# Householder tridiagonalisation: columns carried at a free scale, with the norm, the pivot and the product vector formed in another order

**Profiler page.** How to read it: one execution, slowest core, us unless ns; L and a number is a source line. 1 busy time by engine, 2 the same in 40 slices (tenths; PEclk the granted TensorE clock), 3 DMA queues, 4 the chain that set the end, 5 groups by cost and what they waited for, 6 DMA issues and landing times.

```text
span 649.9 us, 11386 instructions; the slowest of 8 cores (648.5 to 649.9 us)
## 1 busy us (share of the span) xinstructions
PE 438.5 (67%) x2454; PEld 340.9 (52%) x2454; DVE 546.3 (84%) x3565; ACT 298.5 (46%) x942; POOL 213.9 (33%) x712
## 2 busy tenths in 40 slices
PE   1888888877776655544257673670036999999993
PEld 1766666655554433322257563550024788888871
DVE  2888888888888888888898998999973789999982
ACT  0344443444444444444467571221002677778873
POOL 6343444333333333333324330001001134444443
PEclk9999999999999999999996585555556999999997
DMA  6900000000000000000000000000000001001112
GB/s 100 213 3 1 2 1 2 1 2 1 2 1 2 2 1 2 1 2 1 2 1 2 1 2 0 2 1 1 0 1 1 0 2 30 25 25 30 31 46 62
DMA packets 7108, 9.74 MB, mean 15 GB/s; under 512 B 2317, under 2 KB 2949, under 8 KB 7039
## 3 DMA queue, kind: packets, MB, share of 16 engines
q1 hardware_dynamic: 7039, 9.01, 5.9%
HBM read 5.07 MB, written 3.93 MB: 14 GB/s over the span
## 4 chain that ended last, share of the span: by engine, by line
DVE 46%; PE 28%; ACT 10%; POOL 8%; issue 8%; POOLq 0%; DVEq 0%; ACTq 0%
PE bank L1184 10%; DVE inv_pivots L549 7%; DVE Qt L553 5%; DVE refl L381 4%; PE bank L1189 4%; PE bank L1190 3%; PE bank L1191 3%; ACT reflect_cols L1035 3%; POOL A L944 3%; DVE reflect_cols L437 3%; ACT reflect_cols L1028 2%; ACT urow_outer L1017 2%; DVE u_norm L381 2%; DVE piv L634 2%; PE bank L1225 2%
## 5 line engine op out<-in xcount | busy, mean ns | idle before, releaser
L1028 ACT ACTIVATE reflect_cols<-reflect_cols 119x1 f32<-119x1 f32 (+58 forms) x118 | 23.9, 203 | 126.5 <-DVE reflect_cols L437 126.5
L1035 ACT ACTIVATE reflect_cols<-reflect_cols,deltaI 118x1 f32<-118x1 f32 (+58 forms) x118 | 45.6, 386 | 56.3 <-DVE reflect_cols L458 56.3
L1184 PE MATMUL bank<-refl,hident 119*119 119x1 f32 (+58 forms) x236 | 42.7, 249 | 35.0 <-POOL refl L948 35.0
L549 DVE RECIPROCAL inv_pivots<-Qt 120x14 f32<-120x14 f32 x354 | 60.7, 213 | 0.3
L944 POOL TENSOR_TENSOR A<-A,urow_outer 118x118 f32<-118x118 f32 (+58 forms) x118 | 36.0, 305 | 66.1 <-ACT urow_outer L1017 66.1
L1184 PE MATMUL bank<-refl,reflect_cols 119*119 119x2 f32 (+58 forms) x236 | 42.9, 250 | 21.9 <-DVE reflect_cols L452 20.1
L1184 PEld LDWEIGHTS bank<-refl,hident 119*119 119x119 f32 (+58 forms) x236 | 32.6, 193 | 45.2 <-POOL refl L948 45.1
L941 POOL TENSOR_TENSOR mcol<-reflect_cols 118x1 f32<-118x1 f32 (+58 forms) x118 | 21.8, 185 | 104.9 <-DVE reflect_cols L480 102.6
L1184 PEld LDWEIGHTS bank<-refl,reflect_cols 119*119 119x119 f32 (+58 forms) x236 | 32.6, 193 | 42.9 <-DVE reflect_cols L452 42.8
L1184 PE MATMUL bank<-refl 119*119 119x5 f32 (+58 forms) x236 | 43.1, 253 | 15.9 <-DVE refl L381 14.7
L1184 PEld LDWEIGHTS bank<-refl 119*119 119x119 f32 (+58 forms) x236 | 32.6, 193 | 34.3 <-DVE refl L381 32.7
(11 more groups left out here) (418 smaller groups left out, 1455.5 us busy)
## 6 DMA issues: line engine op xcount, KB each, us to landing
x_all<-in_x_dram SPq DMA_DIRECT2D x4, 960.0 KB, 16.9
out_dram<-o SPq DMA_DIRECT2D x16, 240.0 KB, 2.5
w_s<-in_L_gnn_W_dram SPq DMA_DIRECT2D x2, 256.0 KB
b_s<-in_L_gnn_b_dram SPq DMA_DIRECT2D x1, 240.0 KB
wo_s<-in_L_gnn_wo_w_dram SPq DMA_DIRECT2D x1, 60.0 KB
gwb<-in_L_gnn_g_w_dram SPq DMA_DIRECT2D x1, 60.0 KB
phb<-in_L_gnn_ph_w_dram SPq DMA_DIRECT2D x1, 60.0 KB
thb<-in_L_gnn_th_w_dram SPq DMA_DIRECT2D x1, 60.0 KB
```

Of the source, the lines that this page charges most:

```text
L549: step(dve.reciprocal(inv_pivots[:, s, :], Qt[:, i - 1, s, :]))
L1028: act.activation(reflect_cols[0:n, INV_ROOT:INV_ROOT + 1], reflect_cols[0:n, INV_S:INV_S + 1], ACT.Sqrt).then_inc(root_ready, 1)
L1035: act.activation(reflect_cols[0:r, P1:P1 + 1], reflect_cols[0:r, V_COL:V_COL + 1], ACT.Identity, scale=reflect_cols[0:r, INV_NORM:INV_NORM ...
L1184: return te.matmul(dst, lhsT, rhs, start=True, stop=True)
```

**Timings so far.**

| | us |
|---|---|
| time, median of 3 runs (651.43 to 652.22) | 651.93 |
| the profiled execution, its own time | 651.63 |
| its span on the slowest core | 649.9 |
| first and last norm reciprocal (line 437, 118 of them) | 15.5 and 309.2 |
| VectorE busy | 546.3 (84%) |
| TensorE matmuls busy | 438.5 (67%) |
| ScalarE busy | 298.5 (46%) |
| GpSimd busy | 213.9 (33%) |

**Reference program.**

```python
degv = A.sum(axis=0) + A.sum(axis=1) - jnp.diagonal(A)
Ln = dinv[:, None] * (jnp.diag(degv) - A) * dinv[None, :]      # dinv = degv ** -0.5
_, U = jnp.linalg.eigh(Ln)                                     # 120 x 120
agg = jnp.einsum('vn,bvd->bnd', U, h)                          # h = relu(layernorm(x))
...                                                            # W1, W2, attention, batch norm -> z
out = jnp.einsum('nv,bvd->bnd', U, z) + z
```

**Patch.** A step's column is now carried in a scale that is put right later: the product vector is multiplied by the inverse root at once, `proj` is multiplied by the root, `scale_back` keeps the factor of each step, and the off-diagonal entries are multiplied by it once at the end. The doubled norm (`two_root`) is formed first and the pivot is added from PSUM. ScalarE no longer multiplies the product vector by `INV_NORM` (`P1`); it negates it and adds the guard as soon as it is there, and writes `U_BESIDE` after the reflector. The last correction `M2` becomes two operands of the reduction, `GAP_COL` and `D_COL`. The old diagonal comes from a transpose in place of a matmul. Not shown: the declarations of tiles and semaphores (`refl` has 9 planes in place of 7, `scale_back` is new, `p1_ready` is replaced by `guarded`, `beside_ready` and `scale_ready`) and `CONSTS`, which is one higher.

```diff
@@ -54,9 +54,8 @@
     (ROW_SUM, COLUMN_SUM, OWN_WEIGHT, BOTH_SUMS, DEGREE, DEGREE_INV_ROOT, BN_VAR_EPS, BN_INV_STD, BN_SCALE,
      BN_SHIFTED, Z_SQUARED, Z_INV_NORM, LOW_END, BELOW, CHOSEN, LAMBDA, SMALLEST, MINUS_LAMBDA,
      FIRST_SIGN, FIRST_HEAVIER, HEAVIER_SIGN, SIGN, COLUMNS) = range(23)
-    (HALF_SIGN, INV_S, SIGNED_HALF_S, INV_ROOT, ROOT, DCOL, INV_U1, INV_NORM, P1, UV_S, V_COL, HALF_GAP, GAP_PART,
-     CHANGE) = range(14)
-    M2, U_BESIDE, U_HAT, COLUMN_A, A_COLUMN, UNIT, ZERO = range(7)
+    (HALF_SIGN, INV_S, INV_ROOT, ROOT, TWO_ROOT, INV_U1, INV_NORM, V_COL, V_GUARDED, SHARE, GAP, CHANGE) = range(12)
+    GAP_COL, D_COL, U_BESIDE, U_HAT, U_AGAIN, COLUMN_A, A_COLUMN, UNIT, ZERO = range(9)
 
     ctx = ExitStack()
     with ctx:
@@ -426,12 +428,12 @@
 
 
 
-                c, r = n - 1, n - 1
-                dots, pairs, s_ = bank[1][0:n, 0:3], bank[1][0:n, 3:5], bank[1][0:n, 1:2]
-                zcol, proj, half_diagonal = bank[0][0:n, 0:1], bank[2][0:n, 0:2], bank[3][0:r, 0:1]
-                (sign, inv_s, signed_half_s, inv_root, root, dcol, inv_u1, inv_norm, p1, uv_s, vcol, half_gap, gap_part,
+                r = n - 1
+                dots, pairs, s_ = bank[1][0:n, 0:4], bank[1][0:n, 4:6], bank[1][0:n, 2:3]
+                zcol, proj, old_diagonal = bank[0][0:n, 0:1], bank[2][0:n, 0:2], bank[3][0:r, n - 1:n]
+                (sign, inv_s, inv_root, root, two_root, inv_u1, inv_norm, vcol, guard, share, gap_,
                  change) = (reflect_cols[0:n, i:i + 1] for i in range(CHANGE + 1))
-                pre, am = pair_scratch[0:n, :], refl[0:r, COLUMN_A, n - 1:n]
+                am = refl[0:r, COLUMN_A, n - 1:n]
 
                 dve.wait_ge(dots_done, k + 1)
                 dve.reciprocal(inv_s, s_).then_inc(inv_s_ready, 1)
@@ -439,48 +441,49 @@
                 signed = here()
                 if k:
                     dve.wait_ge(dve_steps, mark['second', k - 1])
-                step(ttr(scratch[0:n, 0:3], refl[0:n, M2:U_HAT + 1, n - 1], dots, change))
+                    dve.wait_ge(beside_ready, k)
+                step(ttr(scratch[0:n, 0:4], refl[0:n, GAP_COL:U_HAT + 1, n - 1], dots, change))
                 changed = here()
-                dve.wait_ge(dve_steps, signed)
-                step(dve.tensor_tensor(signed_half_s, s_, sign, op=ALU.mult))
-                scaled = here()
 
                 dve.wait_ge(root_ready, k + 1)
                 step(dve.reciprocal(root, inv_root))
+                rooted = here()
                 dve.wait_ge(z_done, k + 1)
                 dve.wait_ge(dve_steps, changed)
-                dve.tensor_tensor(vcol, change, zcol, op=ALU.add).then_inc(v_ready, 1)
-                dve.wait_ge(dve_steps, scaled)
-                step(stt(pre, inv_root.broadcast_to([n, 2]), signed_half_s, pairs, ALU.mult, ALU.add))
+                stt(vcol, zcol, change, inv_root, ALU.add, ALU.mult).then_inc(v_ready, 1)
+                dve.wait_ge(dve_steps, rooted)
+                step(stt(two_root, inv_root, s_, root, ALU.mult, ALU.add))
+                dve.wait_ge(dve_steps, signed)
                 dve.wait_ge(dve_steps, here())
-                step(stt(u1_norm[0:n, k, :], root.broadcast_to([n, 2]), sign, pre, ALU.mult, ALU.add))
+                step(stt(u1_norm[0:n, k, :], two_root.broadcast_to([n, 2]), sign, pairs, ALU.mult, ALU.add))
                 dve.wait_ge(dve_steps, here())
                 dve.reciprocal(reflect_cols[0:n, INV_U1:INV_NORM + 1], u1_norm[0:n, k, :]).then_inc(inv_u1_ready, 1)
 
                 dve.wait_ge(proj_done, k + 1)
                 dve.wait_ge(inv_s_ready, k + 1)
-                step(dve.tensor_tensor(Db[0:n, k + 1:k + 2], proj[:, 0:1], inv_s, op=ALU.mult))
+                step(stt(Db[0:n, k + 1:k + 2], inv_s, proj[:, 0:1], root, ALU.mult, ALU.mult))
                 measured = here()
                 dve.wait_ge(inv_u1_ready, k + 1)
-                dve.tensor_tensor(refl[0:r, U_BESIDE:U_HAT + 1, r - 1], am.broadcast_to([r, 2]), inv_u1[0:r].broadcast_to([r, 2]),
+                dve.tensor_tensor(refl[0:r, U_HAT:U_AGAIN + 1, r - 1], am.broadcast_to([r, 2]), inv_u1[0:r].broadcast_to([r, 2]),
                                   op=ALU.mult).then_inc(u_ready, 1)
+                step(stt(share, inv_norm, proj[:, 0:1], proj[:, 1:2], ALU.mult, ALU.add))
+                shared = here()
+                dve.tensor_tensor(scale_back[0:n, k + 1:k + 2], inv_norm, root, op=ALU.mult).then_inc(scale_ready, 1)
+                dve.wait_ge(guarded, k + 1)
+                dve.wait_ge(u_ready, k + 1)
+                dve.wait_ge(dve_steps, shared)
+                stt(refl[0:r, COLUMN_A, r - 1:r], refl[0:r, U_HAT, r - 1:r], share[0:r], guard[0:r], ALU.mult, ALU.add).then_inc(a_ready, 1)
+
+                dve.wait_ge(old_diagonal_done, k + 1)
                 dve.wait_ge(dve_steps, measured)
-                step(stt(uv_s, inv_norm, proj[:, 1:2], Db[0:n, k + 1:k + 2], ALU.mult, ALU.add))
-                dve.wait_ge(p1_ready, k + 1)
-                dve.wait_ge(u_ready, k + 1)
-                dve.wait_ge(dve_steps, here())
-                stt(refl[0:r, COLUMN_A, r - 1:r], refl[0:r, U_HAT, r - 1:r], uv_s[0:r], p1[0:r], ALU.mult, ALU.subtract).then_inc(a_ready, 1)
-
-                dve.wait_ge(old_diagonal_done, k + 1)
-                step(stt(half_gap[0:r], Db[0:r, k + 1:k + 2], 0.5, half_diagonal, ALU.mult, ALU.add))
+                step(dve.tensor_scalar(gap_[0:r], Db[0:r, k + 1:k + 2], old_diagonal, -1.0, ALU.add, ALU.mult))
                 halved = here()
                 dve.wait_ge(a_ready, k + 2)
-                step(dve.tensor_tensor(dcol[0:r], refl[0:r, COLUMN_A, r - 1:r], refl[0:r, A_COLUMN, r - 1:r], op=ALU.add))
+                dve.wait_ge(scale_ready, k + 1)
+                step(stt(refl[0:r, D_COL, r - 1:r], refl[0:r, COLUMN_A, r - 1:r], scale_back[0:r, k + 1:k + 2],
+                         refl[0:r, A_COLUMN, r - 1:r], ALU.mult, ALU.add))
                 dve.wait_ge(dve_steps, halved)
-                step(dve.tensor_tensor(gap_part[0:r], refl[0:r, U_HAT, r - 1:r], half_gap[0:r], op=ALU.mult))
-                mark['parts', k] = here()
-                dve.wait_ge(dve_steps, here())
-                step(stt(refl[0:r, M2, r - 1:r], gap_part[0:r], -2.0, dcol[0:r], ALU.mult, ALU.add))
+                step(dve.tensor_tensor(refl[0:r, GAP_COL, r - 1:r], refl[0:r, U_HAT, r - 1:r], gap_[0:r], op=ALU.mult))
                 mark['second', k] = here()
 
             for k in range(STEPS):
@@ -488,7 +491,8 @@
 
             step(dve.tensor_copy(V[:, :], refl[:, U_HAT, 0:STEPS][:, ::-1]))
             mark['reflectors'] = here()
-            step(dve.tensor_scalar(u1_norm[0:1, STEPS, 1:2], refl[0:1, COLUMN_A, 0:1], -1.0, None, ALU.mult))
+            link(dve.tensor_scalar(u1_norm[0:1, STEPS, 1:2], refl[0:1, COLUMN_A, 0:1], -1.0, None, ALU.mult))
+            step(dve.tensor_tensor(u1_norm[0:1, 0:STEPS + 1, 1], u1_norm[0:1, 0:STEPS + 1, 1], scale_back[0:1, :], op=ALU.mult))
             dve.wait_ge(A_ready, STEPS + 1)
             step(dve.tensor_copy(Db[0:1, N - 1:N], A[0:1, 0:1]))
             mark['tridiagonal'] = here()
@@ -900,6 +904,7 @@
                 pool.memset(dst[:, :], value).then_inc(const0, 1)
             pool.memset(refl[:, :, :], 0.0).then_inc(const0, 1)
             pool.memset(u1_norm[:, :, :], 0.0).then_inc(const0, 1)
+            pool.memset(scale_back[:, :], 1.0).then_inc(const, 1)
             pool.wait_ge(const0, 10)
 
             pool.affine_select(out=ident[:, :], in_=ident[:, :], compare_op=ALU.not_equal, fill=1.0,
@@ -937,9 +942,9 @@
             for k in range(STEPS + 1):
                 n = N - 1 - k
                 if k:
-                    pool.wait_ge(dve_steps, mark['parts', k - 1])
-                    pool.tensor_tensor(out=mcol[0:n, :], in0=reflect_cols[0:n, GAP_PART:GAP_PART + 1],
-                                       in1=reflect_cols[0:n, DCOL:DCOL + 1], op=ALU.subtract).then_inc(nm_ready, 1)
+                    pool.wait_ge(dve_steps, mark['second', k - 1])
+                    pool.tensor_scalar(mcol[0:n, :], refl[0:n, GAP_COL, n - 1:n], -0.5, refl[0:n, D_COL, n - 1:n],
+                                       ALU.mult, ALU.subtract).then_inc(nm_ready, 1)
                     pool.wait_ge(urow_outer_ready, k)
                     pool.tensor_tensor(out=A1[0:n, 0:n], in0=A[0:n, 0:n], in1=urow_outer[0:n, 0:n], op=ALU.subtract).then_inc(A1_ready, 1)
                     pool.wait_ge(mrow_outer_ready, k)
@@ -1031,9 +1036,12 @@
                     mrow_product(k, n)
 
                 act.wait_ge(v_ready, k + 1)
-                act.wait_ge(inv_u1_ready, k + 1)
-                act.activation(reflect_cols[0:r, P1:P1 + 1], reflect_cols[0:r, V_COL:V_COL + 1], ACT.Identity,
-                               scale=reflect_cols[0:r, INV_NORM:INV_NORM + 1], bias=deltaI[0:r, r - 1:r]).then_inc(p1_ready, 1)
```

(19 more changed lines are left out.)

**After the run.** Change in run time: +2.0%.

The changed kernel took 665.14 us (median of 4 runs, 664.56 to 665.40) against 651.97 us of the kernel before on the same chip: ratio 1.0202, 95% interval 1.0188 to 1.0216. It is 13.2 us slower, where 2 us were forecast, and outside the range of 645.5 to 659.5 us.

The account below looks back on a forecast made before the run. Latency per step in a chain of 118 dependent steps was taken as the bound, set early by GpSimd's matrix update. 4.0 lost early, 2.5 gained late and 0.5 added make 2 us slower: 653.9 us, 8 in 10 between 645.5 and 659.5.

Parts of the forecast that it names:

- the product vector becomes a three-operand instruction: In each step the product vector goes from 0.15 to 0.22 us; projection and measured diagonal come about 0.07 us later.
- Early steps: Pair product starts later, under GpSimd's matrix update; column 0.07 to 0.13 us later in 40 to 45 steps, 3 to 6 us.
- Late steps: Column no longer waits for ScalarE's P1: 0 to 0.08 us gained in some 70 steps, say 2.5 us.
- Operands in PSUM: Doubled norm and share get a PSUM operand, so they no longer stretch under GpSimd's matrix update; no separate size given.
- Fixed costs: The added memsets and the rescaling cost about 0.5 us.

**Why the prediction was wrong.**

**Main cause of the outcome.** The change put a second wait in front of the instruction that adds the pivot, in the middle of the chain that sets each step. Taken out of the changed kernel alone, it brought 665.14 us down to 655.80 us; put into the kernel before alone, it raised 652.15 us to 660.12 us. That is 9.3 of the 13.2 us lost. Second comes the product vector's multiplication: left out of the changed kernel alone, it brought the time to 660.02 us, 5.1 us less. The wait moves no data and asks for nothing that the one behind it doesn't ask for; with it there, the next instruction starts about 0.07 us later (gap of 0.11 us against 0.04 us) in each of the 118 steps. That alone is about 8 us; the price of the wait was 8.0 to 11.0 us, depending on the kernel, because the delay also decides which instruction falls under GpSimd's update of the matrix: from step 41 to 60 the pair product (the instruction that writes the reflector) did so 12 times with the wait and never without it. The Trainium skill, Perfetto Trace Analysis, Identifying Dependency Chains, says that "instructions waiting on multiple engines may have EventSemaphore instructions inserted prior to the instruction with additional wait conditions". Here both conditions are counts of VectorE's own, but the trace shows the same form: a piece of the queue of 0.02 us and 0.04 us to issue behind it, which go when the wait goes. The Trainium skill, Advanced Engine Details and Errata, Network/Comms, gives 50 to 100 ns for reading a semaphore from the sequencer; 0.07 us lies in that span, though no run here shows that it is the same thing.

**The step that failed: "the product vector becomes a three-operand instruction" as the only delay of the change.** From it the prediction took 0.07 us for the projection and for the measured diagonal (the instruction that reads the projection), and nothing for the branch that runs from the norm to the reciprocal of norm and pivot. Measured, that reciprocal came 0.15 to 0.17 us later on the mean from step 61 on, 0.13 to 0.14 us in the usual step. The 0.07 us of the wait were not in the sum at all, though the line stands in the diff. A further 0.04 us come from the doubled norm, which needs the root, where the first instruction of the old formula needed only the inverse root. The product itself delays this branch by 0.02 us.

**Early steps, forecast 3 to 6 us lost.** The first 40 steps lost 4.7 us (114.4 against 109.7 us), and the pair product did fall under GpSimd's update, in 23 of the 40 against 1 before. The collision was foreseen rightly, but not how often it comes, and that the size agrees is in part luck: it was to come in 40 to 45 steps and came in 35 of the first 60, at 0.13 us each (the column 0.27 to 0.29 us after the update's end against 0.14 to 0.16 us). Nor was it the product alone that pushed it there: with the extra wait removed, the first 40 steps took 113.0 us, and with the product a plain sum as well, 107.7 us. The Trainium skill, SBUF — State Buffer, SBUF: two separate sides, says that a VectorE operation with two SBUF inputs and a GpSimd operation that reads SBUF exclude each other for a whole instruction; by that rule, the trace agrees: 0.29 us for a pair product beside an update from 203.10 to 203.39 us, 0.15 us elsewhere.

**Late steps, forecast 2.5 us gained.** They lost 8.5 us (192.4 against 183.9 us for the last 77). The forecast rested on ScalarE's scaled product vector (`P1`), which the column no longer waits for. Its removal did pay: in the last 17 steps, where the pair product is undisturbed in both kernels, the way from it to the column fell from 0.48 to 0.41 us, within the forecast of 0 to 0.08 us. But it was to pay in some 70 steps, and in the kernel before the column was held by it in about 30, the last ones. It was outweighed ahead of the reciprocal. With the extra wait out and the product a plain sum, which leaves out a multiplication and computes other values, the kernel took 649.07 us, 3.1 us under the kernel before. That total looks like the forecast gain, but it lies elsewhere: the first 40 steps gained 2.0 us (107.7 against 109.7 us), and the late ones only 0.6 us (183.3 against 183.9 us).

**Operands in PSUM.** The prediction said that the doubled norm with the pivot and the share (the column's factor, from the projection) would no longer stretch under the update, and they did not: in the first 20 steps the pivot instruction took 0.22 us against 0.32 us before, and the share 0.21 us against 0.35 us. For the pivot that was more than eaten by its later start, as its reciprocal came 0.07 us later all the same (1.26 against 1.19 us).

**Fixed costs, forecast 0.5 us.** At most 0.2 us showed, by which the stage begins later (15.7 against 15.5 us); the stage grew by 13.1 us, and the kernel by 13.2 us.

**What to carry to other kernels.**

In a chain of short dependent instructions, count the waits ahead of each as well as the instructions: where a later count of the same semaphore covers an earlier one, drop the earlier one, and let an operand be waited for at a place that is off the chain. A formula with fewer instructions can have a longer chain when its first instruction needs a later input. And where VectorE and GpSimd collide, a delay of 0.06 us can push an instruction under an update of 0.4 us, and moving it only helps if the one that takes its place doesn't collide.

**What the runs showed of the hardware.**

- One wait more between two dependent VectorE instructions cost 0.07 to 0.08 us when the first of them had just ended: gaps of 0.11 and 0.12 us against 0.04 us, in two kernels.
- The same wait cost nothing (56.9 against 56.8 us for 20 steps) where the instruction behind it would have been held by GpSimd's update anyway.
- VectorE instructions of 0.14 to 0.21 us took 0.28 to 0.42 us when both of their tensor operands were in SBUF and a GpSimd update of 0.29 to 0.42 us was running, and ended within about 0.02 us of it; the pair product, the measured diagonal and the factor (inverse norm times root) all did. The pivot instruction with one tensor operand from PSUM did not (0.22 us in the first 20 steps, though its sign is a column of SBUF too), where the old one, with both in SBUF, took 0.32 us.
